# Parts for the last heads' products, a split of 6 and 2 tiles at the end, and one head load issued earlier, in a two-attention kernel

## The diff under test

- Each late head's product is made in two parts, tiles 0 to 5 and tiles 6 and 7, each with its own signal, on turns (0,1), (0,2), (1,1) and (1,2) of T in place of (0,2) and (1,2). VectorE takes each part as it comes.
- The second `contexts` product goes from turn (1,5) to (1,6), and both `turned` transposes go from turns (1,6) and (1,7) to behind the last context product, ahead of the last late head.
- `FINISH` ends with parts of 6 and 2 tiles instead of 4 and 4. In these the subtraction and scaling go from VectorE to ScalarE, with scale `rstd` and a bias `shift` = -mean * rstd that VectorE makes.
- The load of the ninth head is issued one head earlier, ahead of the wait for `mrows`; the wait for all writes of q and k goes a phase further on.
- GpSimd's addition of `lnb` to all of `xtok` goes from step 0 to step 6 of A0.

```diff
-TAIL_AT = {(0, 2): ("direct", 0), (0, 4): ("skip", 0), (0, 6): ("skip", 1), (1, 2): ("direct", 1),
-           (1, 4): ("contexts", 0), (1, 5): ("contexts", 1), (1, 6): ("turned", 0), (1, 7): ("turned", 1)}
+TAIL_AT = {(0, 1): ("direct", 0), (0, 2): ("direct", 1), (0, 4): ("skip", 0), (0, 6): ("skip", 1),
+           (1, 1): ("direct", 2), (1, 2): ("direct", 3), (1, 4): ("contexts", 0), (1, 6): ("contexts", 1)}
+LATE_TILES = [(0, 6), (6, 2)]
...
-FINISH = [(0, TB), (TB, TB // 2), (TB + TB // 2, TB // 2)]
+FINISH = [(0, TB)] + [(TB + t0, tiles) for t0, tiles in LATE_TILES]
...
# SyncE
+                    if (kind, r, k) == ("AL", 0, UP - 1):
+                        for s in a_written:
+                            sp.wait_ge(s, 2 * 3 * 16)
-                    if k == UP - 1 and kind not in ("A0", "BE", "T"):
+                    if k == UP - 1 and kind not in ("BE", "T"):
                         load_unit(kind, r, UP, b)
...
-                    if kind == "A0" and k == UP - 1:
-                        for s in a_written:
-                            sp.wait_ge(s, 2 * 3 * 16)
...
-                    if k == UP - 1 and kind == "A0":
-                        load_unit(kind, r, UP, b)
# GpSimd, the addition to xtok
-                    if kind == "A0" and k == 0:
+                    if kind == "A0" and k == 6:
# ScalarE
                             if (kind, k) == ("T", 2):
-                                act.wait_ge(dir_ps, 1)
+                                act.wait_ge(dir_ps, len(LATE_TILES))
...
             walk(phase)
+            for n in range(1, len(FINISH)):
+                t0, tiles = FINISH[n]
+                act.wait_ge(shift_ready, n)
+                for t in range(t0, t0 + tiles):
+                    last = nc.scalar.activation(fin[:, t * D:(t + 1) * D], fin[:, t * D:(t + 1) * D], ACT.Identity,
+                                                bias=shift[:, t - TB:t - TB + 1], scale=rstd[:, t:t + 1])
+                last.then_inc(fin_hat, 1)
# VectorE
             def take_late(n):
-                dve.wait_ge(dir_ps, n + 1)
-                last = late_head(n, 0, TB)
-                last.then_inc(dir_used, 1)
-                dve.wait_ge(dir_used, n + 1)
+                for p, (t0, tiles) in enumerate(LATE_TILES):
+                    dve.wait_ge(dir_ps, 2 * n + p + 1)
+                    late_head(n, t0, tiles).then_inc(dir_used, 1)
+                    dve.wait_ge(dir_used, 2 * n + p + 1)
...
             for n in range(1, len(FINISH)):
-                after(late_head(N_LATE - 1, FINISH[n][0] - TB, FINISH[n][1]))
+                dve.wait_ge(dir_ps, 2 * (N_LATE - 1) + n)
+                after(late_head(N_LATE - 1, *LATE_TILES[n - 1]))
                 last_moments(n)
             for n in range(1, len(FINISH)):
+                t0, tiles = FINISH[n]
+                dve.wait_ge(fin_pow, n + 1)
+                ve.scalar_tensor_tensor(shift[:, t0 - TB:t0 - TB + tiles], mv[:, 2 * t0:2 * (t0 + tiles):2], -1.0,
+                                        rstd[:, t0:t0 + tiles], ALU.mult, ALU.mult).then_inc(shift_ready, 1)
+            for n in range(1, len(FINISH)):
+                dve.wait_ge(fin_hat, n)
                 finish(n)
# TensorE
-            def late_head(n):
+            def late_head(m):
+                n, (t0, tiles) = m // 2, LATE_TILES[m % 2]
...
-                need(pe, dir_used, n)
-                for t in range(TB):
+                need(pe, dir_used, m - 1)
+                for t in range(t0, t0 + tiles):
...
             walk(phase)
-            late_head(N_LATE - 1)
+            for w in range(NCH):
+                tail("turned", w)
+            for p in range(len(LATE_TILES)):
+                late_head(2 * (N_LATE - 1) + p)
```

More of the change, by code:

```diff
@@ L279, in dual_attention_kernel @@
         rec_h = sb("rec_h", [128, TB])
+        shift = sb("shift", [128, TB])
         lng = sb("lng", [128, D])
@@ L306, in dual_attention_kernel @@
                 "mt_ready mrow_sb s2_ready exp_done pv_done ctx_sb vs_ready prep_ps prep_full parts_done v_ready "
-                "node_ready vsrc_in sums_in ctx_in rec_ready rec_out rec_in ctx_ready last_ctx lnode_ps lnode_sb spread_zero spread_in dir_ps dir_used base_ps base_sb base_t xa_ps xa_done fin_ps fin_sb "
+                "node_ready vsrc_in sums_in ctx_in rec_ready rec_out rec_in ctx_ready last_ctx lnode_ps lnode_sb spread_zero spread_in dir_ps dir_used shift_ready fin_hat base_ps base_sb base_t xa_ps xa_done fin_ps fin_sb "
                 "fin_stats fin_pow out_ready stored")
@@ L313, in dual_attention_kernel @@
          parts_done, v_ready, node_ready, vsrc_in, sums_in, ctx_in, rec_ready, rec_out, rec_in, ctx_ready, last_ctx, lnode_ps, lnode_sb, spread_zero, spread_in,
-         dir_ps, dir_used, base_ps, base_sb, base_t, xa_ps,
+         dir_ps, dir_used, shift_ready, fin_hat, base_ps, base_sb, base_t, xa_ps,
          xa_done, fin_ps, fin_sb, fin_stats, fin_pow, out_ready, stored) = [sem(n) for n in sems.split()]
@@ L916, in finish @@
                 t0, tiles = FINISH[n]
[L917 to L921, removed]
+                if n == 0:
+                    dve.wait_ge(fin_pow, 1)
+                    for t in range(t0, t0 + tiles):
+                        last = ve.tensor_scalar(fin[:, t * D:(t + 1) * D], fin[:, t * D:(t + 1) * D],
+                                                mv[:, 2 * t:2 * t + 1], rstd[:, t:t + 1], ALU.subtract, ALU.mult)
+                    after(last)
                 cols = slice(t0 * D, (t0 + tiles) * D)
@@ L1036, in _ @@
                 after(ve.tensor_tensor(fin[:, tok], base[w], fin[:, tok], ALU.add))
-            dve.wait_ge(dir_ps, N_LATE)
             for n in range(1, len(FINISH)):
-                after(late_head(N_LATE - 1, FINISH[n][0] - TB, FINISH[n][1]))
+                dve.wait_ge(dir_ps, 2 * (N_LATE - 1) + n)
+                after(late_head(N_LATE - 1, *LATE_TILES[n - 1]))
                 last_moments(n)
             for n in range(1, len(FINISH)):
+                t0, tiles = FINISH[n]
[4 more added lines that the diff above has]
+                dve.wait_ge(fin_hat, n)
                 finish(n)
```

## The computation

```
xn  = layernorm(x)
# branch A: causal attention, 16 heads of 8, with rope
q, k, v = heads(xn @ qkv_w.T + qkv_b);  q, k = rope(q), rope(k)
A   = softmax(causal(q k^T / sqrt(8))) v @ out_w.T + out_b
# branch B: six nodes in a row; node c, from earlier nodes:
q = ew[c,0] * (nodes[in_q] @ We[eq] + be[eq])        # k and v alike
nodes[c] = act_w[c] * mha(q, k, v, 8 heads of 16, full, not causal) + q
B   = layernorm(nodes[5]) * ln_g + ln_b
out = x + A + B
```

## The kernel as it stood

| | |
|---|---|
| time, median of 3 runs | 1428.47 us (1428.26 to 1432.55) |
| profiled execution | 1424.91 us, its span 1423.1 us |
| TensorE busy | 1382.1 us, 97% |
| VectorE busy | 1265.5 us, 89% |
| ScalarE busy | 1136.4 us, 80% |
| GpSimd busy | 450.4 us, 32% |
| granted TensorE clock | 0.991 |

### Profiler output for the unedited kernel

One profiled execution on the slowest core, in us unless ns is written; L12 is line 12 of the kernel. 1 busy time (PEld: TensorE's weight loads), 2 busy tenths in 40 slices (PEclk: granted clock), 3 DMA queues, 4 the chain that ended last, 5 costly groups with the idle time before them and its releaser, 6 DMA issues.

```text
span 1423.1 us, 60273 instructions
## 1 busy us (share of the span) xinstructions
PE 1382.1 (97%) x26216; PEld 936.1 (66%) x26216; DVE 1265.5 (89%) x1594; ACT 1136.4 (80%) x2125; POOL 450.4 (32%) x936
## 2 busy tenths in 40 slices
PE   6899999999999999999999999999999999999995
PEld 5467777656667666676676766766667667667652
DVE  8889999898989989899899898988989989989886
ACT  3378887688878878888788787887888878878783
POOL 5331114424422433233423332234233332330210
PEclk9899999999999999999999999999999999999998
DMA  8131113343232322333323323233233332321211
GB/s 253 52 110 60 51 56 97 119 142 123 82 125 70 128 101 72 104 109 106 106 76 118 106 71 124 81 122 107 69 101 107 101 107 80 126 98 56 76 38 40
DMA packets 115668, 137.68 MB, mean 97 GB/s; under 512 B 14972, under 2 KB 90109, under 8 KB 115277
## 3 DMA queue, kind: packets, MB, share of 16 engines
q1 hardware_dynamic: 115405, 133.83, 28.7%
HBM read 64.63 MB, written 61.98 MB: 89 GB/s over the span
## 4 chain that ended last, share of the span: by engine, by line
PE 86%; DMA 5%; DVE 4%; SPq 3%; ACT 1%; issue 1%; POOL 1%; ACTq 0%; DVEq 0%; POOLq 0%
PE s L1055 52%; PE cps L1149 25%; PE misc L1055 7%; DMA qs<-mrows 3%; SPq L429 1%; DVE neg_max L963 1%; DMA dram_raw_b<-csb 1%; PE misc L1050 1%; ACT probs L784 1%; DMA ks<-dram_qk_a 0%; PE s L1050 0%; DVE stats L829 0%; SPq L466 0%; DVE fin L848 0%; DVE s L959 0%
## 5 line engine op out<-in xcount | busy, mean ns | idle before, releaser
L784 ACT ACTIVATE probs<-s 128x512 f32<-128x512 f32 x1792 | 1059.3, 599 | 228.0 <-PE s L1055 167.5
L963 DVE TENSOR_REDUCE neg_max<-s 128x1 f32<-128x1024 f32 x768 | 936.8, 1223 | 61.9 <-PE s L1055 8.6
L1055 PE MATMUL s<-qs,ks 99*32 99x512 bf16 (+2 forms) x7680 | 808.1, 370 | 7.1 <-DMA qs<-mrows 4.7
L1055 PE MATMUL s<-ks,qs 96*32 96x512 bf16 (+2 forms) x7680 | 606.6, 370 | 5.7 <-DMA ks<-dram_qk_a 3.4
L1149 PE MATMUL cps<-probs,vs 128*32 128x256 f32 (+1 forms) x7552 | 591.2, 368 | 0.0
L1055 PEld LDWEIGHTS s<-qs,ks 99*32 99x32 bf16 x7680 | 235.5, 94 | 241.1 <-ACT probs L784 97.7
L1149 PEld LDWEIGHTS cps<-probs,vs 128*32 128x32 f32 x7552 | 316.0, 110 | 75.7 <-issue 17.0
L1055 PEld LDWEIGHTS s<-ks,qs 96*32 96x32 bf16 x7680 | 292.4, 97 | 87.9 <-issue 22.8
L633 POOL TENSOR_TENSOR mparts<-neg_max,zeros 128x8 bf16<-128x8 f32 x128 | 26.0, 203 | 782.4 <-DVE neg_max L963 652.8
L959 DVE CUSTOM_DVE_ANT_0 s<-s,mask_q 128x1024 f32<-128x1024 f32 (+7 forms) x256 | 188.0, 786 | 25.1 <-PE s L1055 15.6
L706 POOL TENSOR_TENSOR parts<-full,zeros 128x512 bf16<-128x512 f32 x48 | 61.5, 1281 | 52.7 <-DVE full L941 52.7
(11 more groups left out here) (132 smaller groups left out, 608.4 us busy)
## 6 DMA issues: line engine op xcount, KB each, us to landing
dram_qk_b<-parts SPq DMA_DIRECT2D x48, 384.0 KB, 3.2
qs<-dram_qk_b SPq DMA_DIRECT2D x96, 192.0 KB
ks<-dram_qk_b SPq DMA_DIRECT2D x96, 192.0 KB
dram_qk_b<-parts SPq DMA_DIRECT2D x48, 256.0 KB, 3.3
dram_raw_b<-csb SPq DMA_DIRECT2D x93, 128.0 KB, 4.4
dram_qk_b<-parts SPq DMA_DIRECT2D x48, 128.0 KB, 3.2
vsrc<-srcT SPq DMA_DIRECT2D x12, 512.0 KB, 3.3
ctx_b<-dram_raw_b SPq DMA_DIRECT2D x44, 128.0 KB
```

The source lines that it names most:

```text
L784: nc.scalar.activation(buf[:, lo:hi], s2[bank][:, 0:hi - lo], ACT.Exp, scale=scale).then_inc(exp_done, 1)
L963: last = ve.tensor_reduce(peak, scores, AX.X, ALU.max, negate=True)
L1055: last = te.matmul(dst[c0:c0 + STRIP, :], lhsT[:, c0:c0 + STRIP], rhs, start=start, stop=stop, tile_position=(0, c0))
```

## Measured

The edit hardly moved the run time (-0.18%).

| | before | after |
|---|---|---|
| time, median of 22 runs each | 1426.45 us | 1423.61 us |
| lowest and highest | 1424.49 to 1432.55 | 1421.62 to 1426.65 |
| ratio, 95% interval | | 0.9982 (0.9973 to 0.9990) |
| profiled execution, its span | 1424.91 us, 1423.1 us | 1423.05 us, 1421.3 us |
| granted TensorE clock | 0.991 | 0.991 |

The ratio stands for 2.6 us (1.4 to 3.9). The kernel before also ran faster in the larger set of runs (1426.45 us) than in the three known at first (1428.47 us), so the two medians are to be compared with each other.

What follows compares the result with a forecast made beforehand. TensorE was taken to bound the kernel, with VectorE and ScalarE close behind. Gains of 2.1 + 0.5 + 0.3 = 2.9 us gave 1425.6 us, range 1423.6 to 1427.8, with 0.72 for within 0.3%.

Steps and rivals of the forecast that it cites:

- its three terms: Sum of the forecast gain: 2.1 us at the step from A0 to AL, 0.5 at the end, 0.3 from splitting earlier late products.
- The load frees 2.1 us: Step from A0 to AL: TensorE, VectorE and ScalarE stand still together for the ninth head's load; ending this gains 2.1 us.
- The load is issued a head earlier: Step from A0 to AL: a ninth-head load issued a head earlier has landed by the time TensorE waited 2.0 us.
- Moving GpSimd's addition frees about nothing, and there is room for it in step 6: A0: VectorE sets the pace at the old place; step 6 has some 5 us between maxima for the 4.52 us addition.
- The end gives 0.5 us: Kernel's end: last late product lets VectorE start about 0.3 us sooner, then about 10.8 us instead of 11.0; together 0.5 us.
- the split of the earlier late products 0.3 us: Phase T: making the earlier late products in parts gives perhaps 0.3 us.
- The way to clearly faster: Phase T: late split and freed turns let ScalarE run without holes, some 2 us more; over 0.3% faster given 0.22.
- The way to slower, 1429.5 us: Step 6 and end: addition delays maxima 2 us, three-engine chain costs 2 us more than it saves; over 0.3% slower 0.06.

## Looking back

### Why the prediction was right in sum, and where its terms were off

**The outcome and its main cause.** A gain of 2.9 us was forecast; over 22 runs each the ratio was 0.9982, which is 2.6 us (1.4 to 3.9), below the bound of 0.3%. The forecast time, 1425.6 us, was counted from a median of 3 runs (1428.47 us); the larger set put the kernel before at 1426.45 us, and the 1423.61 us measured lies at the very edge of the stated range (1423.6 to 1427.8). The main cause is the load of the ninth head's q and k. Before, TensorE stood 2.0 us waiting for it and VectorE 2.6 us waiting for TensorE. With the load's move put alone into the old kernel, the stretch around that wait (from the fifth to the sixth copy of `csb`) fell from 8.63 to 6.51 us and the whole took 0.9989 of the time (0.9978 to 1.0000); with everything but that move the stretch stayed at 8.70 us and the whole took 0.9994 (0.9985 to 1.0003). The times of these two kernels overlap, so the cause is shown by the traces: in the five with the load ahead of the `mrows` (the small DMA of a head's row maxima) the stretch took 6.51 to 7.01 us, in the three with it behind them 8.58 to 8.70. In the traces of the two kernels, 1.62 us of the gain lie in that stretch and 0.18 us at the end. The rest of the 2.6 us is not placed (the interval holds the 1.8 us that is); that 2.9 came so near is in part luck, as two of its three terms were too large.

**The load frees 2.1 us.** Right in mechanism, and in size when alone (2.12 us). In the changed kernel's own trace it was 1.62 us: I had not counted that load and `mrows` share one queue. The load's two issues (0.78 and 0.71 us) now come ahead of the `mrows`, which are issued 2.33 us after the head's copy of `csb` and no longer 1.56, and TensorE waited 0.34 us for them. With the load ahead of the store of `csb` as well, the stretch took 6.51 us. The loss was 0 to 0.5 us over the four traces with this order.

**The load is issued a head earlier.** This reading was too literal: the load still goes out in the last step of phase A0, only further ahead in the queue. The issue moved by 2.1 us relative to the head's own work, from 2.89 to 0.77 us behind the copy of `csb`, and what counted was to stand ahead of the `mrows`. Placed right behind them, without the wait for the writes, the load was issued 0.5 us sooner, took 3.95 us and not 3.44, and the stretch gained only 0.05 us (8.58 us); why it took longer stays open.

**Moving GpSimd's addition frees about nothing, and there is room for it in step 6.** Right: it ended at 96.66 us, and the next head's maxima came at 97.19. From the last bias work of VectorE to the first copy of `csb`, where its old place was, the old kernel took 20.93 us (44.24 to 65.17) and the changed one 20.77 (44.88 to 65.65), 0.16 us less. That is not told apart from the variation of this stretch: over all eight traces it took 20.93 and 21.49 us with the addition there, and 20.77 to 21.53 without.

**The end gives 0.5 us, the split of the earlier late products 0.3 us.** These two terms were mis-sized: the stretch from the start of phase T to the end went from 42.75 to 42.57 us, 0.18 us in place of 0.8. The split of the earlier products gained nothing: with the transposes in their old turns, so that only the split was left in that part, the last copy of `csb` came 26.55 us after the start of T, and 26.47 us before the change. The signal after six tiles did bring VectorE in 0.24 us sooner (0.3 forecast). The product itself began 0.30 us later (0.2 forecast). The chain behind it I put at about 10.8 us, at the old rates of VectorE; it took 11.12, longer than the old 10.98, because ScalarE's eight operations took 0.40 us each (3.19 us) where VectorE's take 0.27 (1.62 us for six). With that step on VectorE again the chain took 10.79 us and the stretch from the start of phase T 41.87 us, 0.7 us less than the changed kernel. The Trainium skill ("ScalarE: Activation LUTs", section "What ACT_TABLE_LOAD costs") puts an ACTIVATE at 186 ns + 0.833 ns for each element of a row, plus about 93 ns for each per-partition pointer operand, with some 93 ns overlapped between neighbours. By that rule an operation on 128 elements with scale and bias as pointers takes 479 ns and 386 ns in a row, an estimate; the trace agrees, with a mean of 480 ns and 3.19 / 8 = 0.40 us in a row. The same section has a cost of about 2.66 us for a change of the table set; none shows here, as the trace has a single table load (1.28 us, at 0.73 us, at the start of the kernel) and ScalarE began 0.03 us after its `shift`.

**The way to clearly faster: the split lets ScalarE run without holes in T.** It did not. ScalarE waited 8.6 us for scores in phase T before and after. A product of 2.05 us in one turn left a hole of 2.43 us; in parts, it left 1.72 and 0.81. The holes followed the sum of the added work (2.43 against 2.53 us), not its largest piece. As I read it, the two banks of scores hold only about a turn of exponentials; that was argued, not tried.

**The way to slower, 1429.5 us.** This did not come. Its first half (GpSimd's addition delays the maxima by 2 us) did not happen, as the addition ended 0.53 us ahead of them; its second (the chain over three engines costs more than the work it takes off VectorE) was real, but 0.3 us in the chain and 0.7 us to the end of the kernel, not 2.

### What to carry to other kernels

On a queue that issues its transfers in order, as SyncE's does here, look at what a transfer stands behind: moving a load ahead of one small DMA and its wait took away a stop of three engines, 2.1 us here, and what it was moved in front of then decided whether some of that was lost again. Giving a step of a serial chain to an idle engine did not pay here, as that engine was slower on it (0.40 against 0.27 us) and the first one had nothing else to do meanwhile. Added work on a pipeline's busiest path cost its sum here whether it came whole or in parts, so look for a turn with slack before spreading it.

### What the runs showed that was not expected

Between the sixth and the 126th copy of `csb` all eight kernels do the same work in the same order, yet that stretch took from 1273.60 us (the kernel after) to 1277.89 us (the transposes put back), a spread of 4.3 us, more than the whole change. The granted clock does not explain it (1.00 from 110 to 1378 us in all eight), and its cause stays open. The start varied as well: the first copy of `csb` came between 65.17 and 67.59 us. The granted clock of the window from 35 to 65 us differed too, in kernels with the same work there (busy time by engine, granted clock, DMA share and GB/s; the kernel after first, the transposes put back second):

```profile
35.00:65.00 30.00, 24.83 (x322) 12.47 (x324) 22.95 (x58) 7.68 (x17) 4.97 (x16) 0.83 0.09 28
```

```profile
35.00:65.00 30.00, 26.57 (x306) 13.31 (x306) 21.38 (x54) 8.39 (x22) 3.31 (x12) 0.71 0.09 28
```

TensorE's clock has two levels, 1.2 and 2.4 GHz, so a mean of 0.83 is about a third of the window at the lower one and 0.71 more than half of it, an estimate from the two means. At 0.83 the first copy came at 65.65 us, at 0.71 at 67.59 us. The clock of this window is not all of it, though: with the load right behind the `mrows` it was 0.75, and the first copy came at 65.67 us. For changes of this size the whole time says little in few runs, and stretches between common landmarks of two traces say much more.
